# Routing weights broadcast by DMA from DRAM, and the down projection two chunks behind, in two routed feed-forward stages

## The chip, the cores and the metric

The kernel runs on one core of one Trainium2 chip. The metric is device time in microseconds of one execution, the median of several runs. The profile and the trace are of one further execution on the same kind of chip, and have a time of their own.

## What is computed

The program is a stack of twelve blocks on `x` of 64 sequences x 128 tokens x 128 features, in float32: four layers of self attention, cross attention and a feed-forward block, each added to `x`. The change touches the feed-forward blocks of layers 0 and 3, which are mixtures of experts. Cut to what matters, that of layer 3:

```python
scores = sigmoid(x @ gate_weight.T); sc = scores + gate_bias
# two of four groups are kept, then the six best of 32 experts
tw = take_along_axis(scores, topidx); tw = tw / (tw.sum(-1) + 1e-20) * 0.2
g = einsum('th,ehi->tei', x, w_gate); u = einsum('th,ehi->tei', x, w_up)
eo = einsum('tei,eih->teh', silu(g) * u, w_down)
cw = (one_hot(topidx, E) * tw[..., None]).sum(1)
routed = einsum('te,teh->th', cw, eo)
shared = silu(x @ shared_w_gate) * (x @ shared_w_up) @ shared_w_down
# anchor: 16 small experts of width 32, one per token, weight 0.1
out = routed + shared + 0.1 * anchor
```

Layer 0 has the same form with 32 experts of width 64, a shared expert of width 128, the factor 2.5 and no anchors.

## The kernel before

All of `x` stays in SBUF (`core.x`), tokens on the partitions. Each block of the stack is a stage with its own semaphores and buffers; a barrier stands between two stages. Within a stage every engine has its own program, written out by hand, and engines wait for each other by semaphores. `mlp_stage` builds three of the stages: `L0_ffn` (kind `moe0`), `L3_ffn` (kind `moe3`) and `L2_ffn` (kind `plain`, not gated, not changed by this).

A gated stage computes every expert for every token, and multiplies with a routing weight that is zero for experts not chosen. The tokens are cut into 16 tiles of `T` = 4 blocks of 128, so `NT` = 512 columns. The hidden units of all experts together are cut in chunks of 128: `NCHK` is 17 in `L0_ffn` (16 routed chunks with two experts each, one shared) and 21 in `L3_ffn` (16 routed, 4 of anchors with four owners each, one shared). `routed` are all chunks but the last. Four loops stand in the stage, one for each engine, and each runs over the chunks of a tile, two tiles per turn of a hardware loop, with the first and the last tile written out.

PE, for chunk `k` (L2114 to L2142): waits for `hidden_ready` of chunk `k - 2`, which frees the buffers; gate matmul into `gp` (L2123), up matmul into `up` (L2125), each 128 x 512 in float32 from the turned tile `xT`; then the routing weights of the chunk, spread over its 128 hidden units, into `wb` in PSUM (L2132): a matmul of the 0/1 matrix `pick` with the turned weights `rT`. To keep float32 accuracy in bf16 the weights are there as a sum of three bf16 parts, one below the other on the partitions: in one block of 96 rows in `L0_ffn`, in two blocks (96 and 48 rows) in `L3_ffn`. Then a piece of the next tile's preparation, if chunk `k` has one (`prepare`): at `k` = 1 the transposes of the normalised tile (L2097), at 2 the logits (L2102), from 12 on the transposes of the routing weights (L2111), one group of four per block. Last the down projection of chunk `k - 1` into `y` (L2081), which waits for `hidden_ready` of that chunk. The last chunk of a tile is projected in chunk 0 of the next one (`finish`), and before the down projection of chunk 0 PE waits for `y_read`, since there is one `y`.

ACT: for each chunk the SiLU of `gp` into `act_t` (L2058), then its piece of the preparation: normalising (L2023), copying `xT` (L2034) and the logits (L2040), the exponential of the sigmoid in chunk 3 (L2044), and the copy of the turned weights into `rT` (L2048).

DVE: for each chunk `hidden`: `hid = act * up` (L1958), then `hid = hid * wb` (L1960); the shared chunk has the first alone (L1962). Behind it in chunk 0 the residual of the tile before (`x += y`, L1968), in chunks 0 to 3 the statistics of its four blocks (L149 to L153), and in chunks 2 and 4 to 10 the parts 0 to 7 of the next tile's routing (`route_tokens`); part 7 makes the three bf16 parts (L1946 to L1950). Small operations of DVE that depend on each other are chained by a semaphore of its own (`Chain`), and `per` is the number of those links per tile.

SP loads the weights at the start of the stage (L1840 to L1844), `pick` in two or three copies among them, and has nothing to do after.

## Time and profile before

| | us |
|---|---|
| median of 3 runs | 9826.27 (9819.85 to 9827.52) |
| the profiled execution | 9829.28 |
| its span, first to last instruction | 9827.4 |
| mean granted TensorE clock | 0.804 |

Busy time in the span, from the page:

| engine | us | share |
|---|---|---|
| PE (matmul) | 7061.7 | 72% |
| PEld (weight load) | 4772.8 | 49% |
| DVE | 6257.6 | 64% |
| ACT | 4036.9 | 41% |
| POOL | 2096.7 | 21% |

The span is that of the first to the last instruction; 1.9 us of the execution lie around it. The stages run one after another, so a share over the whole span is a mean over stages with different limits, and has to be read stage by stage. The granted clock is given as a share of full speed. A matmul's listed duration reaches into the next one's, since matmuls are pipelined: what one costs is read from the starts.

### The profile page before, as it was taken

Reading aid. Unit: us, or ns where it says so; the run is one execution under the profiler, and the core shown is the slowest. Engines: PE = TensorE matmul, PEld = TensorE weight load, DVE = VectorE, ACT = ScalarE, POOL = GpSimd, SP = SyncE. Lnnn points to the kernel's source line nnn. Section 1 sums busy time; section 2 is a strip of 40 time slices with the busy share of each in tenths; the row PEclk is TensorE's granted clock in tenths of the full one; section 3 lists DMA queues with packets and bytes.
Section 4 is the critical chain, followed back from the end, with each engine's and each line's share of the span. In section 5 each row is a group of like instructions: output and inputs, shape, how many; then the busy total and the mean of one; then the engine's idle time right before and its main releaser. Section 6 shows DMA issues by size and latency. Waiting matters only on the chain. (4 is left out here: it accounts for less than half of the span.)

```text
span 9827.4 us, 171386 instructions
## 1 busy us (share of the span) xinstructions
PE 7061.7 (72%) x53433; PEld 4772.8 (49%) x53433; DVE 6257.6 (64%) x16011; ACT 4036.9 (41%) x11071; POOL 2096.7 (21%) x2888
## 2 busy tenths in 40 slices
PE   6989998999445558956161000877789688889999
PEld 4657775665334446732030000566556477745554
DVE  6765555665666667857866887577478634455655
ACT  5765553332333334443142000477578544422222
POOL 5852220000000002200002664255156300000000
PEclk9989999999555558978575555677899888889999
DMA  1000000000000000000012001000000000000000
GB/s 32 0 8 14 13 13 20 0 0 2 1 0 0 0 0 16 8 6 0 0 40 76 0 0 34 4 0 0 5 3 0 15 0 0 0 22 0 0 0 18
DMA packets 107221, 86.19 MB, mean 9 GB/s; under 512 B 31946, under 2 KB 95888, under 8 KB 105872
## 3 DMA queue, kind: packets, MB, share of 16 engines
q1 hardware_dynamic: 106670, 80.72, 2.8%
q10 hardware_dynamic: 290, 2.59, 0.1%
q8 instruction: 90, 1.47, 0.1%
q14 instruction: 171, 1.40, 0.0%
HBM read 56.53 MB, written 22.54 MB: 8 GB/s over the span
## 5 line engine op out<-in xcount | busy, mean ns | idle before, releaser
L2058 ACT ACTIVATE L_ffn_act<-L_ffn_g 128x512 f32<-128x512 f32 x608 | 363.0, 597 | 1367.4 <-PE L_ffn_u L2125 1346.6
L1958 DVE TENSOR_TENSOR L_ffn_hid<-L_ffn_act,L_ffn_u 128x512 f32<-128x512 f32 x576 | 395.7, 687 | 591.4 <-ACT L_ffn_act L2058 551.9
L2123 PE MATMUL L_ffn_g<-L_ffn_xT,L_ffn_w_g 128*128 128x512 f32 x1344 | 695.0, 599 | 0.9 <-ACT L_ffn_xT L2036 0.9
L2081 PEld LDWEIGHTS L_ffn_y<-L_ffn_w_d,L_ffn_hid 128*128 128x128 f32 x4864 | 604.8, 191 | 184.2 <-issue 112.8
L3429 PE MATMUL L_attn_out_y<-L_attn_out_w_o,L_attn_out_ot 128*128 128x128 f32 x128 | 50.9, 502 | 893.6 <-ACT L_attn_out_ot L3418 893.6
L2081 PE MATMUL L_ffn_y<-L_ffn_w_d,L_ffn_hid 128*128 128x128 f32 x4864 | 676.0, 282 | 18.1 <-DVE L_ffn_hid L1960 16.0
L2125 PE MATMUL L_ffn_u<-L_ffn_xT,L_ffn_w_u 128*128 128x512 f32 x1216 | 621.9, 593 | 0.0
L370 POOL TENSOR_TENSOR L_xattn_xn<-x_all,rstd_all 128x128 f32 (+1 forms) x64 | 25.5, 398 | 2197.3 <-ACT L_xattn_keys L474 2197.3
L3429 PEld LDWEIGHTS L_attn_out_y<-L_attn_out_w_o,L_attn_out_ot 128*128 128x128 f32 x128 | 32.0, 310 | 909.5 <-ACT L_attn_out_ot L3418 895.3
L1960 DVE TENSOR_TENSOR L_ffn_hid<-L_ffn_hid,L_ffn_wb 128x512 f32<-128x512 f32 x576 | 396.0, 687 | 64.8
L3802 PE MATMUL L_attn_ptp<-ident,L_attn_A 128*128 128x128 f32 x512 | 125.6, 427 | 408.8 <-DVE L_attn_A L3635 408.8
L2987 ACT ACTIVATE L_xattn_E<-L_xattn_ring,L_xattn_top 128x128 f32<-128x128 f32 x1024 | 362.8, 377 | 84.2 <-DVE L_xattn_top L2885 82.4
L1537 POOL TENSOR_TENSOR L_attn_probs<-L_attn_probs,L_attn_decay_s 128x512 f32<-128x512 f32 x256 | 324.5, 1278 | 231.3 <-DVE L_attn_probs L1576 231.3
L3328 POOL TENSOR_TENSOR L_attn_rec_state_times_q<-L_attn_rec_S,L_attn_rec_q 128x512 f32<-128x512 f32 x128 | 243.6, 1903 | 610.0 <-issue 424.5
L2125 PEld LDWEIGHTS L_ffn_u<-L_ffn_xT,L_ffn_w_u 128*128 128x128 f32 x1216 | 231.6, 190 | 292.0 <-issue 292.0
L1204 POOL TENSOR_TENSOR L_attn_hrstd<-L_attn_hvar,L_attn_minus_half 128x32 f32<-128x32 f32 x64 | 348.0, 5438 | 89.3 <-DVE L_attn_hvar L1282 89.3
L1615 ACT ACTIVATE L_attn_probs<-L_attn_probs,L_attn_top 128x128 f32<-128x128 f32 x1024 | 324.7, 388 | 19.7 <-DVE L_attn_top L1582 19.5
L3343 ACT ACTIVATE L_attn_rec_k_sq<-L_attn_rec_k_sq 128x1024 f32<-128x1024 f32 x1 | 1.1, 1056 | 795.1 <-DVE L_attn_rec_k_sq L3385 795.1
L3729 ACT ACTIVATE L_attn_E<-L_attn_dist,L_attn_bias,L_attn_slope 128x256 f32<-128x256 f32 x512 | 258.5, 589 | 166.1 <-DVE L_attn_dist L3626 166.1
L2132 PE MATMUL L_ffn_wb<-L_ffn_rT,L_ffn_pick_b 96*128 96x512 bf16 (+1 forms) x896 | 322.0, 384 | 0.0
L3802 PEld LDWEIGHTS L_attn_ptp<-ident,L_attn_A 128*128 128x128 f32 x512 | 103.4, 229 | 418.6 <-DVE L_attn_A L3635 388.9
L3779 PE MATMUL L_attn_op<-L_attn_xn,L_attn_AT 128*128 128x16 f32 x1024 | 230.0, 375 | 90.7 <-ACT L_attn_AT L3737 90.7
(669 smaller groups left out, 19754.9 us busy)
## 6 DMA issues: line engine op xcount, KB each, us to landing
L_xattn_kraw<-in_ctx_slots SPq DMA_DIRECT2D x64, 77.0 KB, 2.3
L_xattn_vmain<-in_ctx SPq DMA_DIRECT2D x128, 32.0 KB
L_xattn_vrest<-in_ctx SPq DMA_DIRECT2D x256, 6.5 KB
L_xattn_rzd<-L_xattn_rz SPq DMA_DIRECT2D x64, 64.0 KB, 1.9
L_attn_scratch_q<-L_attn_in_conv_q SPq DMA_DIRECT2D x16, 256.0 KB, 2.4
L_attn_scratch_k<-L_attn_in_conv_k SPq DMA_DIRECT2D x16, 256.0 KB, 2.8
L_attn_scratch_v<-L_attn_in_conv_v SPq DMA_DIRECT2D x16, 256.0 KB, 3.1
L_attn_rec_k<-L_attn_scratch_k SPq DMA_DIRECT2D x1, 4096.0 KB
```

The lines of the kernel that those rows point to most:

```text
L1204: pool.tensor_tensor(hrstd[e][:, :], hvar[e][:, :], minus_half[:, :], ALU.pow).then_inc(s["hrstd_ready"], 1)
L1537: pool.tensor_tensor(probs[:, at, :], probs[:, at, :], spread(w["decay"][:, :], 1, 4), ALU.mult)\
L1615: last = act.activation(probs[:, at, :], probs[:, at, :], ACT.Exp, bias=top[b[1] % 2][:, at:at + 1])
L1958: chain.link(dve.tensor_tensor(hid[j][:, :], act_t[j][:, :], up[j][:, :], ALU.mult))
L1960: dve.tensor_tensor(hid[j][:, :], hid[j][:, :], wb[j][:, :], ALU.mult).then_inc(s["hidden_ready"], 1)
L2058: act.activation(act_t[j][:, :], gp[j][:, :], ACT.Silu).then_inc(s["act_ready"], 1)
L2081: last = pe.matmul(yp[:, t, :], hid[j][:, t * P:(t + 1) * P], w["w_d"][:, k, :], start=(k == 0 and t == 0), stop=(gated and k == NCHK - 1) ...
L2123: last = pe.matmul(gp[j][:, :], w["w_g"][:, k, :], xT[p][:, :], start=True, stop=True)
L2125: last = pe.matmul(up[j][:, :], w["w_u"][:, k, :], xT[p][:, :], start=True, stop=True)
L2132: last = pe.matmul(wb[j][:, :], pick[0:rows, k, :], rT[p][n][:, :], start=(n == 0), stop=(n == len(BLOCKS) - 1))
L2987: last = act.activation(E[u][:, at, :], ring[j][:, a, k * P:(k + 1) * P], ACT.Exp, bias=top[u][:, at:at + 1], accum_out=z[u][:, at:at + 1])
L3729: last = act.activation(E[j][:, h, :, :], dist[j][:, :, :], ACT.Exp, bias=bias[:, t, h:h + 1], scale=slope[:, t, h:h + 1])
```

## The change

Three things change in the gated stages.

The routing weights no longer go through three bf16 parts and a matmul. `weight` is 128 columns wide and is turned in float32 by one group of four transposes, ACT copies the result into `rT`, and SP stores it in a DRAM scratch of two slots. From there SP issues one load per routed chunk that writes the weights of that chunk's experts, each repeated over its hidden units, into one of `RING` buffers `wb` in SBUF (8 in `L0_ffn`, 10 in `L3_ffn`), each buffer with its own semaphore. SP waits for `hidden_ready` of the chunk that used the buffer before.

The down projection runs two chunks behind the gate and up projections (`BEHIND = 2`), so the last two chunks of a tile are projected in chunks 0 and 1 of the next. The residual moves in front of `hidden` of chunk 1, and the statistics to chunks 1 to 4.

On DVE the first multiplication writes back into `act_t`, ahead of the wait for the down projection, and the second reads `act_t` and `wb`. Part 7 of the routing goes.

```diff
-    PER_BLOCK = min(P // NW, 3)
-    BLOCKS = [range(n, min(n + PER_BLOCK, 3)) for n in range(0, 3, PER_BLOCK)]
+    RING = (NCHK - 1) // 2
+    BEHIND = 2 if gated else 1
...
-        wb = [st.ps(f"wb{j}", [P, NT]) for j in range(2)] if gated else None
+        wb = [st.sb(f"wb{j}", [P, NT]) for j in range(RING)] if gated else None
+        wb_in = [st.sem(f"wb_in{j}") for j in range(RING)] if gated else None
...
+            weight = st.sb("weight", [P, T, P])
+            rT = st.sb("rT", [NW, NT])
+            scratch = nc.dram_tensor(f"{tag}_scratch", [2, NW, NT], F32).ap()
...
+        def owners(k):
+
+            return (2 * k, P // 2) if k < E // 2 else (E + 4 * (k - E // 2), P // 4)
...
-                for n in range(PER_BLOCK):
-                    sp.dma_start(pick_f[n * NW:(n + 1) * NW, :, :], dram[tag + "_pick"]).then_inc(s["loaded"], 16)
...
+            def spread_weights(m):
+                sp.wait_ge(s["rt_ready"], count(m))
+                sp.dma_start(scratch[m[1] % 2, :, :], rT[:, :]).then_inc(s["stored"], 16)
+                sp.wait_ge(s["stored"], count(m, 16, 16))
+                for k in routed:
+                    if k >= RING:
+                        sp.wait_ge(s["hidden_ready"], count(m, NCHK, k - RING + 1))
+                    elif k and not is_first(m):
+                        sp.wait_ge(s["hidden_ready"], count(m, NCHK, RING + k + 1 - NCHK))
+                    first, rows = owners(k)
+                    sp.dma_start(wb[k % RING][:, :], spread(scratch[m[1] % 2, first:first + P // rows, :], 1, rows))\
+                      .then_inc(wb_in[k % RING], 16)
...
-                if part == 7:
-                    for n in range(3):
...
             def hidden(chain, m, k):
                 j = buffer_of(m, k)
                 dve.wait_ge(s["act_ready"], count(m, NCHK, k + 1))
+                if k in routed:
+                    chain.link(dve.tensor_tensor(act_t[j][:, :], act_t[j][:, :], up[j][:, :], ALU.mult))
                 if k >= 2 or not is_first(m):
                     dve.wait_ge(s["down_done"], count(m, NCHK, k - 1))
                 if k in routed:
-                    chain.link(dve.tensor_tensor(hid[j][:, :], act_t[j][:, :], up[j][:, :], ALU.mult))
-                    dve.wait_ge(s["spread_done"], count(m, len(routed), k + 1))
-                    dve.tensor_tensor(hid[j][:, :], hid[j][:, :], wb[j][:, :], ALU.mult).then_inc(s["hidden_ready"], 1)
+                    dve.wait_ge(wb_in[k % RING], count(m, 32, 16 * (k // RING) + 16))
+                    dve.tensor_tensor(hid[j][:, :], act_t[j][:, :], wb[k % RING][:, :], ALU.mult).then_inc(s["hidden_ready"], 1)
...
                 for k in range(NCHK):
+                    if k == BEHIND - 1 and before:
+                        residual(chain, neighbour(m, -1))
                     if gated:
                         hidden(chain, m, k)
-                    if k == 0 and before:
-                        residual(chain, neighbour(m, -1))
-                    if k < T and before:
-                        statistics(chain, neighbour(m, -1), k)
+                    if BEHIND - 1 <= k < BEHIND - 1 + T and before:
+                        statistics(chain, neighbour(m, -1), k - (BEHIND - 1))
...
-                    if k in routed:
-                        if k == 0:
-                            pe.wait_ge(s["rt_ready"], count(m, len(BLOCKS), len(BLOCKS)))
-                        for n, parts in enumerate(BLOCKS):
-                            rows = len(parts) * NW
-                            last = pe.matmul(wb[j][:, :], pick[0:rows, k, :], rT[p][n][:, :], start=(n == 0),
-                                             stop=(n == len(BLOCKS) - 1))
-                        last.then_inc(s["spread_done"], 1)
                     if behind:
                         prepare(neighbour(m, 1), k)
-                    if k == 0 and before:
-                        finish(neighbour(m, -1))
-                    if k == 1 and before:
+                    if k < BEHIND and before:
+                        finish(neighbour(m, -1), NCHK - BEHIND + k)
+                    if k == BEHIND and before:
                         pe.wait_ge(s["y_read"], count(m, 1, 0))
-                    if k:
-                        down(m, k - 1)
+                    if k >= BEHIND:
+                        down(m, k - BEHIND)
```

## Rows read from the trace of the kernel before

**Rows 1.** windows by stage: us, busy time (count) per engine, PEclk, DMA share, GB/s

```profile
1610.00:2428.00 818.00, 803.75 (x3757) 495.96 (x3755) 538.85 (x1794) 250.33 (x422) 0.00 (x0) 1.00 0.00 1
...
3000.00:3680.00 680.00, 351.24 (x1294) 277.99 (x1293) 453.68 (x940) 258.02 (x503) 0.00 (x0) 0.50 0.00 0
...
8655.00:9807.00 1152.00, 1145.32 (x4974) 621.71 (x4972) 670.60 (x2189) 299.44 (x503) 0.00 (x0) 1.00 0.00 0
```

**Rows 2.** transposes L2097, both stages: durations in ns, first and last start

```profile
L2097 PE MATMUL L_ffn_misc<-ident,L_ffn_xn x52: 270/272/273, 1714.7 to 2330.6; 128*128 128x128 f32 x52
...
L2097 PE MATMUL L_ffn_misc<-ident,L_ffn_xn x56: 272/273/333, 8732.4 to 9668.6; 128*128 128x128 f32 x56
```

**Rows 3.** timeline of PE, a chunk of `L0_ffn`: start us, us, engine, line

```profile
2008.48 0.38 PE L2132 MATMUL L_ffn_wb<-L_ffn_rT,L_ffn_pick_b 96*128 96x512 bf16 x1
...
2008.70 1.05 PE L2081 MATMUL L_ffn_y<-L_ffn_w_d,L_ffn_hid 128*128 128x128 f32 x8
...
2009.59 1.02 PE L2123 MATMUL L_ffn_g<-L_ffn_xT,L_ffn_w_g 128*128 128x512 f32 x2
...
2010.45 1.02 PE L2125 MATMUL L_ffn_u<-L_ffn_xT,L_ffn_w_u 128*128 128x512 f32 x2
...
2011.31 0.38 PE L2132 MATMUL L_ffn_wb<-L_ffn_rT,L_ffn_pick_b 96*128 96x512 bf16 x1
```

**Rows 4.** timeline of PE in chunks of `L3_ffn`, with a weight transpose

```profile
9103.00 0.70 PE L2132 MATMUL L_ffn_wb<-L_ffn_rT,L_ffn_pick_b 96*128 96x512 bf16 x2
...
9103.64 1.16 PE L2081 MATMUL L_ffn_y<-L_ffn_w_d,L_ffn_hid 128*128 128x128 f32 x8
...
9106.35 0.70 PE L2132 MATMUL L_ffn_wb<-L_ffn_rT,L_ffn_pick_b 96*128 96x512 bf16 x2
...
9130.81 0.66 PE L2111 MATMUL L_ffn_misc<-ident,L_ffn_route 128*128 128x128 f32 x4
```

**Rows 5.** timeline of DVE, `L3_ffn`: residual, hidden chunks 6 and 10, part 7

```profile
9090.59 0.68 DVE L1968 TENSOR_TENSOR x_all<-x_all,L_ffn_y 128x512 f32 x1
...
9110.52 0.69 DVE L1958 TENSOR_TENSOR L_ffn_hid<-L_ffn_act,L_ffn_u 128x512 f32<-128x512 f32 x1 [0.74 <-ACT L_ffn_act L2058]
...
9125.32 0.69 DVE L1958 TENSOR_TENSOR L_ffn_hid<-L_ffn_act,L_ffn_u 128x512 f32<-128x512 f32 x1 [0.19 <-PE L_ffn_y L2081]
...
9126.73 0.25 DVE L1946 CAST L_ffn_part_b<-L_ffn_weight 128x192 bf16<-128x192 f32 x1
```

**Rows 6.** groups of DVE by line, an operation with both sources in SBUF

```profile
L1971 DVE TENSOR_TENSOR x_all<-x_all,L_ffn_xres 128x512 f32 x14 | 9.7, 692 | 94.3 <-PE L_ffn_y L2089 94.3
```

**Rows 7.** timeline of ACT and DVE in a chunk of `L0_ffn`

```profile
2011.51 0.60 ACT L2058 ACTIVATE L_ffn_act<-L_ffn_g 128x512 f32<-128x512 f32 x1 [2.23 <-PE L_ffn_u L2125]
...
2012.14 0.69 DVE L1958 TENSOR_TENSOR L_ffn_hid<-L_ffn_act,L_ffn_u 128x512 f32<-128x512 f32 x1 [1.33 <-ACT L_ffn_act L2058]
...
2012.95 0.69 DVE L1960 TENSOR_TENSOR L_ffn_hid<-L_ffn_hid,L_ffn_wb 128x512 f32<-128x512 f32 x1
```

**Rows 8.** timeline of SP's queue at the start of `L3_ffn`

```profile
8614.59 1.07 SPq L1844 DMA_DIRECT2D L_ffn_pick<-in_L_ffn_pick  x2
```

**Rows 9.** windows in three transfers: `c_all`, final store, weights of `L0_ffn`

```profile
7788.00:7792.00 4.00, 0.00 (x0) 0.00 (x0) 0.00 (x0) 0.00 (x0) 0.00 (x0) 0.50 0.83 191
...
9815.00:9819.00 4.00, 0.00 (x0) 0.00 (x0) 0.00 (x0) 0.00 (x0) 0.00 (x0) 0.50 1.02 290
...
1576.00:1580.00 4.00, 0.00 (x0) 0.00 (x0) 0.00 (x0) 0.00 (x0) 0.00 (x0) 0.50 1.01 424
```

**Rows 10.** DMA view, 6942.7 to 6944.2 in 40 slices, loads of 2 KB rows

```profile
GB/s 437 382 437 273 437 437 382 437 382 437 382 382 492 328 437 164 382 218 273 218 109 1 0 0 0 0 0 0 0 0 0 0 0 0 0 0 0 0 0 0
```

**Rows 11.** DMA issues: KB each, us from issue to landing, a store in DRAM

```profile
L_attn_scratch_q<-L_attn_in_conv_q SPq DMA_DIRECT2D x16, 256.0 KB, 2.4
```

**Rows 12.** timeline of ACT around the exponential in `L3_ffn`

```profile
9099.86 0.60 ACT L2058 ACTIVATE L_ffn_act<-L_ffn_g 128x512 f32<-128x512 f32 x1 [2.42 <-PE L_ffn_u L2125]
...
9103.39 0.60 ACT L2058 ACTIVATE L_ffn_act<-L_ffn_g 128x512 f32<-128x512 f32 x1
```

More of the change, by code:

```diff
@@ L1806, in mlp_stage @@
             tot = st.sb("tot", [P, T])
[L1807 to L1813 removed]
+            weight = st.sb("weight", [P, T, P])
+            rT = st.sb("rT", [NW, NT])
+            scratch = nc.dram_tensor(f"{tag}_scratch", [2, NW, NT], F32).ap()
             lower = st.sb("lower", [P, EG, EG])
[L1815 removed]
+        n_loads = 16 * (len(w) + (1 if gated else 2))
         block = ctx.enter_context(nc.Block())
@@ L1849, in _ @@
             sp.wait_ge(s["loaded"], n_loads)
+            def spread_weights(m):
[10 more added lines that the diff above has]
+                      .then_inc(wb_in[k % RING], 16)
+            if gated:
+                spread_weights((None, 0))
+                with sp.Fori(0, tiles // 2 - 1) as i:
+                    spread_weights((i, 1))
+                    spread_weights((i, 2))
+                spread_weights((None, tiles - 1))
         @block.vector
@@ L1855, in _ @@
             if gated:
-                for r in route:
-                    once.link(dve.memset(r[:, :, :], 0.0))
-                once.link(dve.tensor_copy(pick[:, :, :], pick_f[:, :, :]))
+                once.link(dve.memset(weight[:, :, :], 0.0))
                 once.link(dve.memset(first8[:, :, :], -1e30))
@@ L1992, in _ @@
             if gated:
-                for part in range(8):
+                for part in range(7):
                     route_tokens(once, (None, 0), part)
             experts(once, (None, 0), before=False)
-            per = ((34 if kind == "moe3" else 24) + len(routed) + 1 if gated else 2) + 3 * T
+            per = ((29 if kind == "moe3" else 19) + len(routed) + 1 if gated else 2) + 3 * T
             with dve.Fori(0, tiles // 2 - 1) as i:
@@ L2044, in prepare @@
                     act.activation(sig[:, :, :], sig[:, :, :], ACT.Exp).then_inc(s["exp_ready"], 1)
-                if gated and R_TURN <= k < R_TURN + len(BLOCKS):
-                    n = k - R_TURN
-                    act.wait_ge(s["rt_done"], count(m, len(BLOCKS), n + 1))
-                    act.activation(rT[m[1] % 2][n][:, :], misc[0:len(BLOCKS[n]) * NW, :], ACT.Copy).then_inc(s["rt_ready"], 1)
+                if k == R_TURN:
+                    act.wait_ge(s["rt_done"], count(m))
+                    act.activation(rT[:, :], misc[0:NW, :], ACT.Copy).then_inc(s["rt_ready"], 1)
             def experts(m, behind=True):
@@ L2083, in down, with finish @@
                 last.then_inc(s["down_done"], 1)
-            def finish(m):
-                down(m, NCHK - 1)
+            def finish(m, k):
+                down(m, k)
+                if k < NCHK - 1:
+                    return
                 if not gated:
@@ L2104, in prepare @@
                     last.then_inc(s["logits_done"], 1)
-                if gated and R_TURN <= k < R_TURN + len(BLOCKS):
-                    n = k - R_TURN
+                if k == R_TURN:
                     pe.wait_ge(s["route_ready"], count(m))
-                    if n:
-                        pe.wait_ge(s["rt_ready"], count(m, len(BLOCKS), n))
                     for t in range(T):
-                        last = pe.transpose(misc[:, t * P:(t + 1) * P], route[n][:, t, :], core.ident[:, :])
+                        last = pe.transpose(misc[:, t * P:(t + 1) * P], weight[:, t, :], core.ident[:, :])
                     last.then_inc(s["rt_done"], 1)
@@ L2150, in _ @@
             experts((None, tiles - 1), behind=False)
-            finish((None, tiles - 1))
+            for k in range(NCHK - BEHIND, NCHK):
+                finish((None, tiles - 1), k)
 MAGIC = 1.5 * 2.0 ** 23
@@ L3916, in chunks_out @@
         return np.concatenate(ws, axis=0).reshape(-1, P, P).transpose(1, 0, 2)
-    def pick(rows, groups):
-        owner = np.concatenate([first + np.arange(n * width) // width for first, n, width in groups])
-        return (np.arange(rows)[:, None] == owner[None, :]).astype(np.float32).reshape(rows, -1, P)
     t = "L3_xattn_"
@@ L3958, in layout @@
     a[t + "w_r"], a[t + "b_r"] = x[t + "gate_w"].T, np.tile(x[t + "gate_bias"], (P, 1))
-    a[t + "pick"] = pick(32, [(0, 32, 64)])
     t = "L3_ffn_"
@@ L3970, in layout @@
     a[t + "w_r"], a[t + "b_r"] = x[t + "gate_weight"].T, np.tile(x[t + "gate_bias"], (P, 1))
-    a[t + "pick"] = pick(48, [(0, 32, 64), (32, 16, 32)])
     t = "L1_ffn_"
```

26 lines of the change are left out of this document (6 added, 20 removed).

## The prediction

> **What bounds the kernel now.** I read the windows by stage first, then the engine timelines inside the two stages that the diff touches, then the DMA view. The change touches only `L0_ffn` (1610 to 2428 us) and `L3_ffn` (8655 to 9807 us). In both, PE is busy 98 to 99% of the time at a granted clock of 1.00, the upper of its two levels (2.4 GHz), while DVE is busy 66% and 58% and the DMA engines do nothing [rows 1]. So TensorE sets the end of both, and the other ten stages keep their time. One tile (17 chunks in the first stage, 21 in the last) takes (2330.3 - 1714.7)/12 = 51.3 us and (9668.3 - 8732.4)/13 = 72.0 us [rows 2]; the last transpose of the group of four starts 0.3 us after its first, which I took off. Inside a chunk the starts of PE's operations give their real cost, since their listed durations overlap. First stage: `wb` 0.22, down 0.89, gate 0.86, up 0.86, together 2.83 us [rows 3]. Last stage: 3.35 us from `wb` to `wb`, of which `wb` takes 0.64 (two matmuls, the second on 48 rows) and the down projection 0.99 [rows 4].
>
> **What is taken off TensorE.** The matmuls of `wb` go: 256 chunks x 0.22 = 56 us in the first stage; 320 chunks x (0.64 + the 0.10 by which the down projection behind it was longer) = 237 us in the last. Of the transposes of routing weights the last stage loses one of two groups of four per tile, 16 groups of which each is listed with 0.66 us [rows 4] and takes about 0.5 of PE's own time, since it overlaps its neighbours: 8 us. Together 301 us of PE time, all of it on the path while PE is the bound. A chunk would then be 2.61 us in both stages.
>
> **What is taken off VectorE.** Part 7 of the routing goes (the split in three bf16 parts), seven operations of about a quarter of a microsecond [rows 5], some 1.7 us per tile. The second multiplication now reads two SBUF tiles and not PSUM: 692 ns for such an operation of the same size [rows 6] against 0.69 us [rows 7], so nothing. The first keeps its price; it only no longer waits for the down projection. Where DVE has slack now this is free.
>
> **What is moved.** With the down projection two chunks behind, PE asks for hidden chunk k-1 before gate k+1. From the start of up: 1.06 us to the activation's start, 0.63 to the first multiplication, 0.81 to the second, 0.75 to its end and the wait [rows 3, 7], so 3.25 us, while PE reaches gate k+1 4.36 us after the start of up k-1 at the new pace. The slack is 1.1 us; before it was 0.86 + 0.22 + 0.89 + 1.72 + 0.22 - 3.25 = 0.7 in the first stage and, with its longer terms, 1.6 in the last. The residual moves in front of hidden chunk 1; it waits for the down projection that PE now issues behind gate and up 1, and takes 0.68 us and its own wait, 0.85, before the multiplications [rows 5], which end 3.3 us after that pair, against the 3.5 us that PE has other work. Nothing there.
>
> **What is added: the DMA stream.** Per tile SP waits for the turned weights, stores them (64 or 96 KB), waits for the landing, and issues 16 or 20 loads of 128 x 2 KB = 256 KB. SP has nothing else to do; an issue costs it about half a microsecond (two in 1.07 us) [rows 8]. 256 KB per 2.61 us is 100 GB/s; all 16 DMA engines move 424 GB/s with long rows [rows 9] and about 410 with rows of 2 KB [rows 10]. So with 16 engines the stream is hidden behind PE, 8 or 10 chunks ahead.
>
> The question is how many engines one such load uses. Its source pattern is 2 rows x 64 repeats x 512 values for a routed chunk and 4 x 32 x 512 for an anchor chunk: the outermost dimension has 2 or 4 steps. The trace of before has one large transfer whose outermost dimension isn't a multiple of 16, the load of `c_all` over 77 partitions: it holds 191 GB/s, where the final store, also in runs of 512 B but over 128 partitions, holds 290 [rows 9]. The ratio is 0.66, and 11, the largest divisor of 77 up to 16, over 16 is 0.69. I read this as a transfer being cut evenly along its outermost dimension, one cut per engine. Then a routed load runs on 2 engines and an anchor load on 4, always the same ones as I take it (were they other ones each time, it would be the first rival), and the ring of buffers can't help, since its loads queue one behind another. This is the forecast's mechanism.
>
> The Trainium skill (DMA: Bandwidth & Descriptors, section "Why a DMA increments its semaphore by 16 and not by 1") has the same cut as a rule: an engine count that divides the slowest dimension of both patterns, at most 16. Its section "Rules for kernel authors" adds that an outermost dimension of c < 16, a zero-stride one among them, confines the transfer to c engines. By that rule the sum is the one below; without it, if the cut followed the 128 destination partitions alone, it would be that of the first rival. The 0.66 of `c_all` agrees with it.
>
> **The sum.** One engine moves 410/16 = 25.6 GB/s [rows 10]. A routed load takes 262144 B / 51.2 GB/s = 5.12 us, an anchor load 2.56. Ends: 424/16 gives 4.95 [rows 9], and 290/16 = 18.1 GB/s, the rate of short runs, gives 7.24. Per tile there is one hole: the store stands in the same queue behind the loads still open, must land, and only then can the first load of the next tile be issued. A landing in DRAM takes 2.4 us from its issue [rows 11], and the first data of the next load need an issue and a start, at most as long again; between 0 (if other loads were still open) and 4.8 us, taken at 3, as both steps are there but the store's issue is hidden behind the open loads. First stage: 16 x 5.12 + 3 = 84.9 us a tile, x 16 = 1359, against 818: +541. Last stage: 16 x 5.12 + 4 x 2.56 + 3 = 95.2, x 16 = 1523, against 1152: +371. TensorE's 301 us no longer count; they are idle time.
>
> One term is unknown: PE would be busy 52 to 60% of the time at full clock. A stage with PE busy 52% ran at a granted clock of 0.50, the lower level (1.2 GHz) [rows 1]. At that level a chunk is 5.2 us, about the pace of the loads, so it costs little in routed chunks, but 2.7 us in each of 5 faster chunks of the last stage's tile. Between 0 and 16 x 13 = 210 us; I take 40, since the ring lets PE catch up whenever the clock is high. The prologue loses the loads of `pick` (0.8 and 1 MB, about 2 us each) and gains a store and a load: nothing in sum.
>
> The profiled execution took 9829.3 us, 3 us over the median. 9829 + 541 + 371 + 40 = 10,781; forecast **10,780 us**. Its own range: 4.95 us per load, no hole, no clock term is 16 x 79.2 + 16 x 89.1 = 2693 against 1970, so 10,550, and I go to 10,400 for engines that are a little faster alone than together; 7.24 us per load is 16 x 118.8 + 16 x 133.3 = 4034, so 11,890, taken to 11,950.
>
> **Rivals.** *Sixteen engines.* The loads are cut by the destination's partitions and hide. For it: the destination has 128, and every load of 128 partitions in the trace is fast. Against it: `c_all`. Then VectorE becomes a second bound in chunks 4 to 10. In the last stage it works without a pause for 14.8 us from hidden chunk 6 to hidden chunk 10 [rows 5], where PE would want 4 x 2.61 = 10.4: 4.4 us behind. The exponential's two table loads put 3.53 us between two activations [rows 12], 0.9 over the pace; chunk 4, with 4.1 us of work once the statistics shift into it, adds 1.5, and chunk 5 0.2. Of these 7.0 us 1.1 is slack: 5.9 us of waits per tile. PE alone needs 21 x 2.61 + 1.9 for the transposes and logits = 56.7, so 62.6 us against 72.0: -150 us. First stage the same way: 17 x 2.61 + 2.1 = 46.5, and 3.9 - 1.1 = 2.8 behind (its chunks 6 to 9 are lighter by 3.1), 49.3 against 51.3: -32 us. That gives **9,645 us**. This is the rival on the other side: it decides once a load lands in under 2.6 us, that is from four engines up for the routed loads.
>
> *The clock is the bound.* PE stays at 1.2 GHz for both stages: 17 x 5.22 + 4.2 = 93 us and 21 x 5.22 + 3.8 = 113 us a tile, +670 and +656: **11,155 us**. For it: the stage at 52% and 0.50. Against: at that clock PE would be busy without a pause, and busy stages run at 1.00.
>
> *Short-run rate.* Two engines at 18.1 GB/s each: **11,890 us**. Against: rows of 2 KB moved 410.
>
> **How the numbers follow.** Forecast 0.60, slow clock 0.12, short-run rate 0.08, sixteen engines 0.18, something else 0.02. The range 10,400 to 11,950 holds the first three, 0.80; the fast case stays out with its 0.18. A measurement here can tell 0.2% from no change. Faster 0.18, within 0.2% 0.01, slower 0.81.
>
> **What would show it.** Right: loads of `wb` that start 5 us apart, a DMA share near 2/16 = 0.12 at about 50 GB/s in both stages, the second multiplication (not the first) waiting for a DMA, PE busy some 55 to 65%, tiles of about 85 and 95 us, and in the four anchor chunks a pace of 2.6 us. Wrong: about 100 GB/s at a chunk of 2.6 us, with PE waiting for `hid` in chunks 7 to 12 only. If loads start 7 us apart the rate was off; if PE is full at 0.50, it was the clock.

## The result, and the profile after

| | before | after |
|---|---|---|
| median | 9825.32 us (4 runs, 9819.85 to 9827.52) | 10850.79 us (4 runs, 10822.16 to 10856.85) |
| ratio | | 1.1039 (95% interval 1.1019 to 1.1059) |
| profiled execution | 9829.28 us | 10822.16 us |

The changed kernel is 1025 us slower. Its page (span, busy time, slices, the first DMA queue, the chain that ended last, the group of the second multiplication):

```profile
span 10820.4 us, 169657 instructions
...
PE 7212.5 (67%) x52410; PEld 4892.7 (45%) x52473; DVE 6186.4 (57%) x15784; ACT 4021.7 (37%) x11055; POOL 2100.8 (19%) x2888
...
PEclk9989998888855555997676555777999888888888
DMA  0000001111100000000002000000000000111111
GB/s 29 0 11 14 13 25 49 49 49 49 49 7 0 0 0 10 8 8 2 0 24 82 0 0 31 3 0 4 2 0 14 0 0 15 51 55 55 53 55 65
...
q1 hardware_dynamic: 183198, 232.57, 6.3%
...
DMA 12%; PE 2%; DVE 1%; SPq 0%; ACT 0%; issue 0%; DVEq 0%
...
L1969 DVE TENSOR_TENSOR L_ffn_hid<-L_ffn_act,L_ffn_wb 128x512 f32<-128x512 f32 x576 | 398.7, 692 | 1615.9 <-DMA L_ffn_wb<-L_ffn_scratch 1251.1
```

The slices show both stages at once: slices 7 to 11 and the last six have a DMA digit of 1 and a flat 49 to 55 GB/s (65 in the last slice, with the final store in it), and PE's digits there have gone down to 6 and 7. The chain that ended last is 12% of `wb<-scratch`, 1300 us in transfers, where before it had none. Before the second multiplication (L1969) VectorE now sits idle 1251 us in total for that transfer.

The windows of the two stages, in the columns of rows 1:

```profile
1605.00:3010.00 1405.00, 972.69 (x3492) 571.32 (x3492) 505.38 (x1683) 244.19 (x415) 0.00 (x0) 0.87 0.13 49
9216.00:10795.00 1579.00, 1150.86 (x4235) 677.20 (x4236) 631.99 (x2079) 281.61 (x478) 0.00 (x0) 0.88 0.15 54
```

PE busy 69 and 73% (98 and 99% in [rows 1]), granted clock 0.87 and 0.88 (1.00), DMA share 0.13 and 0.15. Two engines of sixteen are 0.125, and the anchor chunks of the last stage lift its share. From the start of their own weight loads to those of the next stage, or to the final store, the stages took 862.4 and 1200.3 us before, 1451.5 and 1629.6 after: +589 and +429, 1018 us. The rest of the program was 25 us shorter in this execution, which no step explains.

The transposes at the start of each tile, as in [rows 2], first stage and last stage:

```profile
L2107 PE MATMUL L_ffn_misc<-ident,L_ffn_xn x56: 272/272/273, 1693.1 to 2837.8; 128*128 128x128 f32 x56
```

```profile
L2107 PE MATMUL L_ffn_misc<-ident,L_ffn_xn x56: 272/273/273, 9315.6 to 10602.7; 128*128 128x128 f32 x56
```

56 matmuls are 14 tiles, and the last one of a group of four starts 0.3 us after the first, so (2837.5 - 1693.1)/13 = 88.0 us and (10602.4 - 9315.6)/13 = 99.0 us per tile, against 51.3 and 72.0.

The longest waits in the first stage (us in total, times, longest):

```profile
DVE L_ffn_hid L1969 <- DMA L_ffn_wb<-L_ffn_scratch: 622.7, 194, 4.7
...
PE L_ffn_g L2130 <- DVE L_ffn_hid L1969: 423.8, 243, 2.8
DVE L_ffn_hid L1969 <- PE L_ffn_y L2089: 179.6, 57, 4.1
```

The timeline of some chunks there; idle time and its releaser stand in brackets:

```profile
2028.00 0.69 DVE L1969 TENSOR_TENSOR L_ffn_hid<-L_ffn_act,L_ffn_wb 128x512 f32<-128x512 f32 x1 [4.05 <-DMA L_ffn_wb<-L_ffn_scratch]
...
2033.36 0.69 DVE L1969 TENSOR_TENSOR L_ffn_hid<-L_ffn_act,L_ffn_wb 128x512 f32<-128x512 f32 x1 [4.06 <-PE L_ffn_y L2089]
...
2038.69 0.69 DVE L1969 TENSOR_TENSOR L_ffn_hid<-L_ffn_act,L_ffn_wb 128x512 f32<-128x512 f32 x1 [4.04 <-DMA L_ffn_wb<-L_ffn_scratch]
...
2051.80 0.69 DVE L1969 TENSOR_TENSOR L_ffn_hid<-L_ffn_act,L_ffn_wb 128x512 f32<-128x512 f32 x1 [3.08 <-DMA L_ffn_wb<-L_ffn_scratch]
...
2052.55 1.75 PE L2130 MATMUL L_ffn_g<-L_ffn_xT,L_ffn_w_g 128*128 128x512 f32 x2 [1.70 <-DVE L_ffn_hid L1969]
...
2057.14 0.69 DVE L1969 TENSOR_TENSOR L_ffn_hid<-L_ffn_act,L_ffn_wb 128x512 f32<-128x512 f32 x1 [3.08 <-PE L_ffn_y L2089]
...
2057.89 1.12 PE L2130 MATMUL L_ffn_g<-L_ffn_xT,L_ffn_w_g 128*128 128x512 f32 x2 [0.78 <-DVE L_ffn_hid L1969]
```

Hidden chunks start 5.3 us apart (2028.00, 2033.36, 2038.69, and again 2051.80, 2057.14; between them stand those of the shared chunk and of the next tile's start). Each gate matmul comes right behind a second multiplication. At 2033.36 and 2057.14 the releaser is put down as PE's down projection, but by the code such a multiplication waits for the down projection of two chunks before, and for 2033.36 that one had ended by 2026.3. The load was the wait there too: in the trace's DMA packets the ends of the loads stand at 2027.39, 2032.74 and 2038.09, 5.35 us apart, and each multiplication starts 0.6 us behind one. The same holds for 52 of the 58 waits in this stage that are put down to PE: they end 0.5 to 0.7 us behind a load, so most of the 179.6 us belong to the loads as well. The gate pair of 1.75 us in place of 1.12 is TensorE partly at its lower level: from 2052.5 to 2057.1 the granted clock has a mean of 0.63.

SP's queue shows the same from the side of the issuer (one line of ACT between, the copy that makes the store's data), and the tile view has its shortest, median and longest issue in ns:

```profile
2013.55 8.91 SPq L1860 DMA_DIRECT2D L_ffn_wb<-L_ffn_scratch  x2
...
2015.22 0.57 ACT L2056 ACTIVATE L_ffn_rT<-L_ffn_misc 32x512 f32<-32x512 f32 x1
...
2022.98 6.88 SPq L1852 DMA_DIRECT2D L_ffn_scratch<-L_ffn_rT  x1
...
2038.77 73.57 SPq L1860 DMA_DIRECT2D L_ffn_wb<-L_ffn_scratch  x16
2112.45 5.13 SPq L1852 DMA_DIRECT2D L_ffn_scratch<-L_ffn_rT  x1
```

```profile
L1860 SPq DMA_DIRECT2D L_ffn_wb<-L_ffn_scratch x576: 487/5156/7783, 1597.4 to 10779.5; - x192
```

An issue takes 5156 ns at the median where I had half a microsecond: SP stands at the instruction until the transfers ahead have moved on. It had nothing else to do but the store. That one could have gone at 2015.8, when ACT had made its data, but SP stood in its loads until 2022.5, and then took 6.88 us for the store itself. The DMA view from 2028 to 2048, 0.5 us a slice, shows the hole while the store lands: two spikes of 102 and 111 GB/s, then, as the loads run out, a slice of 25, three of zero and one of 41. The spikes hold 57 KB over the loads' 49 GB/s, fourteen sixteenths of the store's 64 KB. The store landed only at 2038.8, behind the last load; as I read it, its other two sixteenths stood on the two engines that had the loads before them.

```profile
GB/s 49 49 49 49 102 111 49 49 49 49 49 45 53 45 53 45 49 49 45 49 25 0 0 0 41 53 53 49 49 70 53 49 49 41 33 33 49 49 49 57
```

### The profile page after: what moved, and what is told of

It reads as the page before. It is cut to its first block and busy times, and to the rows that moved or that the text cites. A ratio compares the mean times of both kernels' runs of the same rounds, so it can differ in the third digit from the quotient of the medians.

```text
span 10820.4 us, 169657 instructions
## 1 busy us (share of the span) xinstructions
PE 7212.5 (67%) x52410; PEld 4892.7 (45%) x52473; DVE 6186.4 (57%) x15784; ACT 4021.7 (37%) x11055; POOL 2100.8 (19%) x2888
## 5 line engine op out<-in xcount | busy, mean ns | idle before, releaser
L2130 PE MATMUL L_ffn_g<-L_ffn_xT,L_ffn_w_g 128*128 128x512 f32 x1344 | 891.8, 751 | 865.8 <-DVE L_ffn_hid L1969 864.6
L1969 DVE TENSOR_TENSOR L_ffn_hid<-L_ffn_act,L_ffn_wb 128x512 f32<-128x512 f32 x576 | 398.7, 692 | 1615.9 <-DMA L_ffn_wb<-L_ffn_scratch 1251.1
L2089 PEld LDWEIGHTS L_ffn_y<-L_ffn_w_d,L_ffn_hid 128*128 128x128 f32 x4864 | 712.6, 212 | 345.3 <-issue 340.2
L2132 PE MATMUL L_ffn_u<-L_ffn_xT,L_ffn_w_u 128*128 128x512 f32 x1216 | 796.3, 744 | 0.0
L2130 PEld LDWEIGHTS L_ffn_g<-L_ffn_xT,L_ffn_w_g 128*128 128x128 f32 x1344 | 224.3, 209 | 968.8 <-DVE L_ffn_hid L1969 960.0
L370 POOL TENSOR_TENSOR L_xattn_xn<-x_all,rstd_all 128x128 f32 (+1 forms) x64 | 25.6, 401 | 2786.8 <-ACT L_xattn_keys L474 2786.8
L1964 DVE TENSOR_TENSOR L_ffn_act<-L_ffn_act,L_ffn_u 128x512 f32<-128x512 f32 x576 | 394.3, 685 | 178.1 <-ACT L_ffn_act L2066 132.7
L2132 PEld LDWEIGHTS L_ffn_u<-L_ffn_xT,L_ffn_w_u 128*128 128x128 f32 x1216 | 286.5, 236 | 382.7 <-issue 382.7
L1304 ACT ACTIVATE L_attn_probs<-L_attn_scores,L_attn_top 128x128 f32<-128x128 f32 x1024 | 293.5, 382 | 1.2
```

Source lines behind the costliest of these rows:

```text
L1304: last = act.activation(probs[:, at, :], src, ACT.Exp, bias=top[e][:, at:at + 1])
L1964: chain.link(dve.tensor_tensor(act_t[j][:, :], act_t[j][:, :], up[j][:, :], ALU.mult))
L1969: dve.tensor_tensor(hid[j][:, :], act_t[j][:, :], wb[k % RING][:, :], ALU.mult).then_inc(s["hidden_ready"], 1)
L2089: last = pe.matmul(yp[:, t, :], hid[j][:, t * P:(t + 1) * P], w["w_d"][:, k, :], start=(k == 0 and t == 0), stop=(gated and k == NCHK - 1) ...
L2130: last = pe.matmul(gp[j][:, :], w["w_g"][:, k, :], xT[p][:, :], start=True, stop=True)
L2132: last = pe.matmul(up[j][:, :], w["w_u"][:, k, :], xT[p][:, :], start=True, stop=True)
```

## The experiments

### How many engines a load uses

Three kernels bring the same bytes to the same buffers, and change the source pattern's outermost dimension from 2 (4 for anchors) to 64 (32), to 4 (8) and to 16 (32). The first also cuts the destination into pieces of 64 (32) partitions; the other two leave it at 128.

One load per owner:

```diff
-                    sp.dma_start(wb[k % RING][:, :], spread(scratch[m[1] % 2, first:first + P // rows, :], 1, rows))\
-                      .then_inc(wb_in[k % RING], 16)
+                    for o in range(P // rows):
+                        sp.dma_start(wb[k % RING][o * rows:(o + 1) * rows, :],
+                                     scratch[m[1] % 2, first + o:first + o + 1, :].broadcast_to([rows, NT]))\
+                          .then_inc(wb_in[k % RING], 16)
...
-                    dve.wait_ge(wb_in[k % RING], count(m, 32, 16 * (k // RING) + 16))
+                    uses = [16 * P // owners(c)[1] for c in routed if c % RING == k % RING]
+                    dve.wait_ge(wb_in[k % RING], count(m, sum(uses), sum(uses[:k // RING + 1])))
```

> The changed kernel with one load per owner of hidden units instead of one per chunk: each reads one row of the scratch, repeated over 64 (or 32) partitions, so no pattern has an outermost dimension of 2 or 4. Bytes, rows read and destination are the same. Theory (a load is cut along its outermost dimension, 2 of 16 engines for a routed chunk): the outermost dimension is now 64 or 32, all 16 engines work, loads hide, VectorE and TensorE are the bound: 9645 us (9600 to 9720), about 100 GB/s in both stages. Rival (reading the same 2 KB of DRAM 64 times over is what is slow, whatever the number of engines): 24.5 GB/s per row stays, 10,850 us.

Measured: 9587.08 us (9579.45 to 9589.98), ratio to the kernel before 0.9755 (0.9737 to 0.9773), 13 us under the range expected. The same 64 reads of the same 2 KB row now hide: VectorE waits 3.7 us for them in both stages together. Windows of both stages, then one line of the issues, then the waits of TensorE in the first and in the last stage:

```profile
1605.00:2380.00 775.00, 743.01 (x3495) 476.30 (x3493) 520.01 (x1705) 246.34 (x419) 0.00 (x0) 1.00 0.28 88
8605.00:9555.00 950.00, 899.59 (x4161) 572.16 (x4162) 628.49 (x2030) 274.93 (x468) 0.00 (x0) 1.00 0.28 86
```

```profile
L1861 SPq DMA_DIRECT2D L_ffn_wb<-L_ffn_scratch x1280: 302/533/1383, 1601.5 to 9527.7; - x183
```

```profile
PE L_ffn_g L2133 <- DVE L_ffn_hid L1972: 24.2, 29, 0.9
```

```profile
PE L_ffn_g L2133 <- DVE L_ffn_hid L1972: 50.7, 44, 1.4
```

The DMA engines move 88 and 86 GB/s, not 49 and 54, the clock is back at 1.00, and an issue takes half a microsecond. What TensorE still waits for is the hidden chunk, 24 and 51 us: VectorE's burst, as the first rival had it.

Rows stored twice, and eight times (`R` = 2 and 8):

```diff
-            scratch = nc.dram_tensor(f"{tag}_scratch", [2, NW, NT], F32).ap()
+            scratch = nc.dram_tensor(f"{tag}_scratch", [2, NW, R, NT], F32).ap()
...
-                sp.dma_start(scratch[m[1] % 2, :, :], rT[:, :]).then_inc(s["stored"], 16)
+                sp.dma_start(scratch[m[1] % 2, :, :, :], spread(rT[:, :], 1, R)).then_inc(s["stored"], 16)
...
-                    sp.dma_start(wb[k % RING][:, :], spread(scratch[m[1] % 2, first:first + P // rows, :], 1, rows))\
+                    sp.dma_start(wb[k % RING][:, :], spread(scratch[m[1] % 2, first:first + P // rows, :, :].rearrange("o r t -> (o r) t"), 1, rows // R))\
```

> The changed kernel with every row of the weights stored twice in the scratch, one below the other, and still one load per chunk: its source pattern is 4 rows x 32 repeats (8 x 16 for anchors). Theory (engines by the outermost dimension): 4 engines for a routed chunk, 8 for an anchor one, 5.35/2 = 2.7 us and 1.35 us per load. A tile of L0_ffn is then 16 x 2.7 + 2 = 45 us of loads against 49 us of TensorE and VectorE, one of L3_ffn 51 against 62.6: loads just hide, 9645 to 9750 us. Rival (slow by the repeats of one row): half the repeats per row but the same reads of one page, between 10,000 and 10,850 us.

> The changed kernel with every row of the weights stored eight times in the scratch: source pattern 16 rows x 8 repeats (32 x 4 for anchors), one load per chunk, the store eight times larger (512 or 768 KB per tile). Theory: 16 engines, loads of about 0.7 us, 9645 us (9600 to 9720), the same as with a load per owner within 0.3%; the larger store costs 2 us of the DMA engines per tile, hidden. Rival (repeats of one row are slow): faster than the changed kernel, but behind the load per owner or equal only by chance.

Measured: 9629.25 us (9617.22 to 9637.76) with two, ratio 0.9796 (0.9775 to 0.9816); 9599.89 us (9594.35 to 9608.89) with eight, ratio 0.9767 (0.9748 to 0.9787). The first lies 16 us under its expected range, the second at the low end of it. Rows of `R` = 2, the issues and the idle time of DVE that a load ended:

```profile
L1860 SPq DMA_DIRECT2D L_ffn_wb<-L_ffn_scratch x576: 507/589/5352, 1604.1 to 9575.5; - x192
...
  DMA L_ffn_wb<-L_ffn_scratch: 14.5, 10
```

With four engines the loads just hide: 14.5 us of waits for them are left in both stages together, against 1251, and a median issue is 589 ns. One step from 2 to 4 rows in the outermost dimension is worth 1220 us; the next ones to 16 and 64 add 29 and 13. Where the loads hide, the time no longer tells the number of engines, but the trace's DMA packets do: each load ends in packets of 4 B, which I take as one for each engine used. In the changed kernel the window of the first stage holds 750, which is 2 for each of 255 loads and 16 for each of 15 stores (one of each landed ahead of it). For `R` = 2 the window 1605 to 2390 holds 1264, which is 4 for each of 256 loads and 16 for each of 15 stores; for `R` = 8 it holds 4352, which is 16 for each of 256 loads and of 16 stores. So the engines that a load uses follow its source pattern's outermost dimension, and the repeats of one row are not what made it slow.

### The hole between two tiles

The store issued by ACT, behind the copy that makes its data:

```diff
-                sp.wait_ge(s["rt_ready"], count(m))
-                sp.dma_start(scratch[m[1] % 2, :, :], rT[:, :]).then_inc(s["stored"], 16)
...
                     act.activation(rT[:, :], misc[0:NW, :], ACT.Copy).then_inc(s["rt_ready"], 1)
+                    act.wait_ge(s["rt_ready"], count(m))
+                    act.dma_start(scratch[m[1] % 2, :, :], rT[:, :]).then_inc(s["stored"], 16)
```

> The changed kernel with the store of the turned weights issued by ACT on its own queue right behind their copy, no longer by SP behind the open loads. The first loads of the next tile can then be issued before the last ones of this tile have landed. Theory (the loads are the bound, and a tile is 16 x 5.35 us, plus 4 x 2.7 in L3_ffn, plus a hole of about 2 us while the store lands): the hole closes, 32 tiles x 2 us = 64 us less, 10,790 us (10,750 to 10,820). Rival (the hole isn't on the path, since the shared chunk covers it): no change, 10,850 us.

Measured: 10767.27 us (10762.18 to 10778.51), ratio to the kernel before 1.0956 (1.0934 to 1.0978), 84 us less than the changed kernel where 64 were expected, and inside the expected range. Its transposes, first stage and last stage:

```profile
L2107 PE MATMUL L_ffn_misc<-ident,L_ffn_xn x52: 272/273/273, 1706.6 to 2734.6; 128*128 128x128 f32 x52
```

```profile
L2107 PE MATMUL L_ffn_misc<-ident,L_ffn_xn x52: 272/272/273, 9301.6 to 10459.2; 128*128 128x128 f32 x52
```

52 matmuls are 13 tiles: (2734.3 - 1706.6)/12 = 85.6 us and (10458.9 - 9301.6)/12 = 96.4 us, 2.4 and 2.6 us less per tile. 85.6 is 16 x 5.35, and 96.4 leaves 10.8 for four anchor loads, 2.7 each. With nothing but loads in them, the tiles give the price of a load: 262144 B in 5.35 us on two engines, 24.5 GB/s for each.

### Whether TensorE's clock costs anything

This kernel leaves out three of the four matmuls of every down projection but those of a tile's first and last chunk, so its output lacks them:

```diff
-                for t in range(T):
+                for t in range(1 if gated and 0 < k < NCHK - 1 else T):
                     last = pe.matmul(yp[:, t, :], hid[j][:, t * P:(t + 1) * P], w["w_d"][:, k, :],
```

> The changed kernel with three of the four matmuls of the down projection left out in all chunks but the first and the last of a tile (their hidden units are missing from the output): TensorE loses 15 x 0.67 = 10 us per tile of L0_ffn and 19 x 0.67 = 13 us of L3_ffn. Theory (the loads on two engines are the only bound, TensorE idles and its clock costs nothing): no change, 10,850 us within 0.3%. Rival (part of the 1,000 us is TensorE at its lower clock, since it idles): TensorE has less to do at either clock, so that part shrinks, by 40 us or more.

Measured: 10842.12 us (10830.43 to 10848.59), ratio to the kernel before 1.1026 (1.1007 to 1.1044), 9 us or 0.1% under the changed kernel, within their spread (10822.16 to 10856.85 there); the 40 us or more of the rival are not there. Its windows inside the two stages:

```profile
2000.00:2500.00 500.00, 313.74 (x750) 153.33 (x749) 180.64 (x600) 89.19 (x154) 0.00 (x0) 0.81 0.13 49
9500.00:10500.00 1000.00, 648.81 (x1552) 319.60 (x1552) 406.72 (x1364) 182.96 (x312) 0.00 (x0) 0.82 0.15 54
```

TensorE is busy 63 and 65%, at a clock of 0.81 and 0.82, and the transfers go on at 49 and 54 GB/s. Its clock and its work cost nothing that can be seen here, as long as it waits for loads.

### The other half of the change alone

The kernel before, with its matmuls for `wb`, and from the change only the order: the residual in front of hidden chunk 1, the first multiplication into `act_t`, and

```diff
-                    if k == 0 and before:
-                        finish(neighbour(m, -1))
-                    if k == 1 and before:
+                    if k < BEHIND and before:
+                        finish(neighbour(m, -1), NCHK - BEHIND + k)
+                    if k == BEHIND and before:
                         pe.wait_ge(s["y_read"], count(m, 1, 0))
-                    if k:
-                        down(m, k - 1)
+                    if k >= BEHIND:
+                        down(m, k - BEHIND)
```

> The kernel before with the second half of the change alone: down projection two chunks behind, residual and statistics moved, the first multiplication into act_t; the weights still come from the matmuls in PSUM. Theory (it only gives the hidden chunk 0.9 us more time before TensorE asks for it): the waits of TensorE for hidden chunks (11 + 5 us) and for y_read go, 10 to 25 us less, 9810 us. Rival (the residual in front of hidden chunk 1 delays TensorE once per tile): 32 tiles x 0.5 us or more, 9840 us or slower.

Measured: 9823.58 us (9814.12 to 9828.85), ratio 0.9992 (0.9982 to 1.0002). The interval goes from 18 us faster to 2 us slower, so neither the low end of the 10 to 25 us nor no gain at all is excluded; a loss of 16 us is. The waits that should have gone went only in part: in the first stage TensorE waits 8.9 us for hidden chunks where it waited 11.0, in the last none where it waited 5.0. From the kernel before, then two lines from this one:

```profile
PE L_ffn_y L2081 <- DVE L_ffn_hid L1960: 11.0, 15, 0.8
```

```profile
DVE x_all L1970 <- PE L_ffn_y L2083: 30.7, 16, 2.4
...
PE L_ffn_g L2127 <- DVE L_ffn_hid L1962: 8.9, 14, 0.6
```

The 30.7 us in which the residual waits for the down projection are DVE's idle time, which costs nothing here. From weight loads to weight loads the two stages took 856.4 and 1195.9 us in this profile, 10 us less than before; one profile on each side makes that a hint and no more.

The reverse, the kernel with rows stored eight times and `BEHIND = 1`:

> The changed kernel with rows stored eight times (16 engines per load) and the down projection one chunk behind as in the kernel before. Theory: the slack of a hidden chunk falls from 1.1 us to 0.2 us, once per burst of routing work on VectorE; two bursts a tile, 32 tiles, some 30 to 60 us slower than with two behind (9600 us): 9630 to 9660. Rival (one behind is as good, as VectorE's work over the burst sets the time either way): 9600 us.

Measured: 9647.06 us (9642.99 to 9653.52), ratio 0.9815 (0.9799 to 0.9831). That is 47 us slower than with two behind (9599.89). So the order is worth nothing clear of the noise in the kernel with matmuls and 47 us once loads replace them. The size fits the cause expected, a slack of 0.2 us in a chunk of 2.61 us, but that cause is shown only in part: TensorE's waits for hidden chunks are 46.8 and 57.6 us in the two stages, against 34.6 and 50.7 with two behind, 19 us of the 47.

### Two queues

Does a load always run on the same two engines? The loads of the second half of each tile go to GpSimd's queue, patterns as they were, with semaphores of their own (a small GpSimd operation carries the waits):

```diff
-                for k in routed:
-                    if k >= RING:
-                        sp.wait_ge(s["hidden_ready"], count(m, NCHK, k - RING + 1))
-                    elif k and not is_first(m):
+                for k in routed[:RING]:
+                    if k and not is_first(m):
...
+            for k in routed[RING:]:
+                pool.wait_ge(s["hidden_ready"], count(m, NCHK, k - RING + 1))
+                turn(k - RING + 1)
+                first, rows = owners(k)
+                pool.dma_start(wb[k % RING][:, :], spread(scratch[m[1] % 2, first:first + P // rows, :], 1, rows))\
+                    .then_inc(wb_late[k % RING], 16)
```

> The changed kernel with the same loads and patterns (outermost dimension 2 or 4), but those of chunks 8 and up (L0_ffn) or 10 and up (L3_ffn) issued by GpSimd on its own queue. Theory with the assumption of the prediction (a load always runs on the same two engines): the two queues share them, 49 GB/s in all, no change, 10,850 us. Rival (which engines a load takes depends on the queue or the turn): the two streams run side by side, up to 98 GB/s, and a tile needs 8 or 10 loads of 5.35 us in each; what is left is the wait for the first loads of a tile, which can't start before the weights are turned at chunk 12: 9650 to 10,000 us.

Measured: 10063.76 us (10048.28 to 10077.46), ratio 1.0242 (1.0221 to 1.0262): 787 us less than the changed kernel, 64 us over the top of the rival's range. VectorE still waits 495 us for loads in both stages together. The DMA view from 1900 to 2000 us of its first stage (2.5 us a slice, packets and share of 16 engines by queue, and the landing of one load):

```profile
GB/s 101 98 86 98 100 53 38 49 46 0 26 38 51 37 55 52 49 51 73 125 135 73 48 70 98 88 102 93 95 102 91 49 38 51 38 0 26 44 48 41
...
q0 software_dynamic: 6153, 3.18, 11.0%
q1 hardware_dynamic: 1606, 3.17, 8.7%
...
L_ffn_wb<-L_ffn_scratch POOLq DMA_DIRECT2D x11, 256.0 KB, 7.8
L_ffn_scratch<-L_ffn_rT SPq DMA_DIRECT2D x2, 64.0 KB, 1.6
```

Long stretches lie at about 49 GB/s, one stream, or at 91 to 102, two streams. So the two queues don't share one pair of engines. The two slices of 125 and 135 GB/s (1947.5 to 1952.5), behind three GpSimd issues at 1941.1, 1944.6 and 1946.9, have more than two streams in them. Their packets by queue:

```profile
q0 software_dynamic: 536, 0.57, 33.9%
q1 hardware_dynamic: 39, 0.08, 4.5%
```

GpSimd's loads move 0.57 MB in 5 us, 114 GB/s, so they don't all run on one pair either, and SP's load falls to 16 GB/s beside them, as it would if they took its two engines in their turn. The assumption of the prediction holds within SP's queue only.

### What is left in the fast version

The kernel with a load per owner, and the routing in other chunks:

```diff
-        X_TURN, LOGITS, EXP, ROUTE, R_TURN = (1, 2, 3, 4, 12) if gated else (2, None, None, None, None)
+        X_TURN, LOGITS, EXP = (1, 2, 3) if gated else (2, None, None)
+        ROUTE, R_TURN = {"moe0": ((5, 6, 7, 9, 10, 11), 13), "moe3": ((5, 7, 9, 11, 12, 13), 15), "plain": (None, None)}[kind]
...
-                    if gated and behind and ROUTE <= k < ROUTE + 6:
-                        route_tokens(chain, neighbour(m, 1), 1 + k - ROUTE)
+                    if gated and behind and k in ROUTE:
+                        route_tokens(chain, neighbour(m, 1), 1 + ROUTE.index(k))
```

> The kernel with one load per owner (9587 us) and the six parts of the next tile's routing spread over more chunks: 5, 6, 7, 9, 10, 11 in L0_ffn and 5, 7, 9, 11, 12, 13 in L3_ffn in place of 4 to 9, the turn of the weights at chunk 13 and 15. Theory (what is left over TensorE's own time is VectorE's burst in chunks 4 to 9; TensorE waits 24 and 51 us for hidden chunks): half of it or more goes, 9530 to 9560 us. Rival (those waits come from the exponential and its table loads in chunk 3, which stays): 9580 us.

Measured: 9513.53 us (9506.50 to 9522.85), ratio to the kernel before 0.9679 (0.9662 to 0.9695), 16 us under the expected range. It beats both kernels: 312 us or 3.2% under the one before. Transposes in the first and in the last stage, and TensorE's waits for hidden chunks in each:

```profile
L2111 PE MATMUL L_ffn_misc<-ident,L_ffn_xn x52: 272/273/273, 1660.3 to 2229.4; 128*128 128x128 f32 x52
```

```profile
L2111 PE MATMUL L_ffn_misc<-ident,L_ffn_xn x52: 272/273/273, 8685.6 to 9378.1; 128*128 128x128 f32 x52
```

```profile
PE L_ffn_g L2134 <- DVE L_ffn_hid L1973: 13.2, 16, 0.9
```

```profile
PE L_ffn_g L2134 <- DVE L_ffn_hid L1973: 6.8, 16, 1.0
```

The tiles take (2229.1 - 1660.3)/12 = 47.4 us and (9377.8 - 8685.6)/12 = 57.7 us, 0.9 and 1.0 us over the 46.5 and 56.7 that the prediction gave TensorE alone. Of 74 us gained, the waits account for 55: they went from 24 and 51 us to 13 and 7. The other 19 no row shown here explains. The exponential, which stayed in chunk 3, was not the cause of the 55.

The same spread in the kernel before, with its seven parts in chunks 5, 6, 7, 9, 10, 11, 12 and 5, 7, 9, 11, 12, 13, 14 and its first turn at 14 and 16:

> The kernel before (weights by matmul, one chunk behind) with the seven parts of the routing spread over chunks 5, 6, 7, 9, 10, 11, 12 in L0_ffn and 5, 7, 9, 11, 12, 13, 14 in L3_ffn, the turn of the weights at 14 and 16. Theory (the burst costs only what TensorE waits for hidden chunks, 11 + 5 us, while the chunk is 2.8 and 3.35 us long): 10 to 16 us less, 9812 us. Rival (the spread is worth the 73 us it gave in the kernel with one load per owner, wherever it is applied): 9755 us.

Measured: 9811.85 us (9799.81 to 9834.10), ratio 0.9991 (0.9981 to 1.0001): 19 us faster to 1 us slower. The rival's 73 us are excluded, the 10 to 16 us are neither shown nor excluded; in its profile the two stages take 854.2 and 1194.6 us, 14 less than before, again one profile against one. VectorE's burst is worth spreading for more than that only when the chunk gets shorter.

## Why the prediction was right

It forecast 10,780 us (10,400 to 11,950), and 10,850.79 was measured. Step by step:

- **The bound before.** TensorE in both stages, the other ten untouched. Held: the two stages grew by 1018 us and the rest of the program shrank by 25, which makes up the 993 us between the profiled executions.
- **What a load uses.** Two engines for a routed chunk, four for an anchor one, read from the 191 against 290 GB/s of [rows 9]. Shown by the windows (share 0.13, 49 GB/s), by the runs with an outermost dimension of 4, 16 and 64, and by the 4 B packets. The premise was weaker than the prediction made it: the `c_all` row has a DMA share of 0.83 beside its 191 GB/s, where eleven engines of sixteen would be 0.69, and the prediction passed over that. The Trainium skill (DMA: Bandwidth & Descriptors, "Why a DMA increments its semaphore by 16 and not by 1") has the count as the largest up to 16 that divides the slowest dimensions of both patterns; the times with 2, 4, 16 and 64 agree with it, as does the price of an anchor load, half that of a routed one.
- **The price of a load.** 5.12 us from 25.6 GB/s per engine; measured 5.35 and 2.7, 24.5 GB/s. This is the term that was mis-sized most: 32 x 16 x 0.23 = 118 us and 16 x 4 x 0.14 = 9 us. It lies inside the ends taken (4.95 and 7.24).
- **The hole.** 3 us taken, 2.4 and 2.6 measured by closing it: 32 x 0.5 = 16 us too many. That the store sits behind open loads is shown by its issue of 6.88 us and by its landing 15.8 us after that issue began.
- **The clock.** 40 us taken, nothing measured. The mean fell to 0.87 and 0.88, not to 0.50, and a chunk at a mean of 0.62, 4.6 us from the gate at 2028.75 to the end of its down projection, still fits between two loads 5.35 us apart.
- **Together.** 912 + 118 + 9 - 16 = 1023, against 1018 in the stages. That the forecast came within 0.7% is in part luck: the loads were taken 127 us too cheap, and 16 of the hole and 40 of the clock, which nothing bears out, made up for nearly half of it.
- **An issue of half a microsecond.** Wrong: 5.16 us, since SP stands until earlier transfers move on. For the loads themselves it cost nothing. For the store it may have a part in the hole, beside its place in the queue; the run with the store on ACT takes it out of both at once, so the two are not told apart.
- **Always the same two engines.** Right for SP's queue, wrong as a general statement: loads on a second queue ran beside them.
- **PE busy 55 to 65%.** It was 69 and 73%, since part of its work ran at the lower level: a gate matmul is listed with 751 ns on average over the program, against 599 before.
- **What is moved.** No row shows a cost of the residual or of the order in the changed kernel, where TensorE waits for loads; alone they were not run in it. With matmuls for `wb` the run lies between 18 us faster and 2 us slower, with fast loads they give 47 us.
- **The rival of sixteen engines.** It wasn't what happened, but a load per owner is that case: 9587 us, where 9645 was worked out. The waits per tile were overstated: 5.9 and 2.8 us, and TensorE waited 51/16 = 3.2 and 24/16 = 1.5. The place was right, as the spread shows.

The other two rivals fell: neither of the two stages ran at 0.50, and short runs' 18.1 GB/s wasn't the rate.

## What to carry to other kernels

Before a transfer is called hidden, look at the outermost dimension of its source pattern as it stands in the code, not at its bytes: a broadcast of two rows to 128 partitions ran on two of sixteen DMA engines and took 5.35 us for 256 KB, and the same bytes as one load per row cost half a microsecond of issue each and hid. A DMA share that stands at 0.13 is the sign of it, with bandwidth flat, an issue as long as the transfer, and the consumer waiting for a load that was issued many chunks ahead. A deeper ring should not help then, since the loads themselves set the pace (argued, not run). And an engine freed by such a move shows its full gain only after the next bound, here VectorE's burst, is spread: 238 us came with the loads that hide (the new order of the down projection included), another 74 with the spread.

## What the runs showed that was not expected

- The issue instruction on SP lasted as long as the transfers ahead of it, 5156 ns at the median against 533 with a load per owner: it seems that the queue holds few loads of this kind, as the last issue of a tile ended at 2112.3 and the store behind it had landed by 2126.7, 14 us or 2.7 loads later.
- A load issued by GpSimd landed in 7.8 us from its issue (median) and used more packets, 6153 for 3.18 MB against 1606 for 3.17 MB on SP's queue; 5443 packets of the two queues are under 512 B, so its mean of 517 B is not the size of a data packet. Beside SP's stream the two queues moved 91 to 102 GB/s in all, and up to 135 where several GpSimd loads were open.
- Part of a store can stand behind a load of two engines while the rest of it is done: fourteen sixteenths went out at 2030 to 2031, the landing came at 2038.8.
- The rest of the program, which none of these edits touches, differed by up to 25 us between two profiled executions. Differences of that size between single profiles are not to be read.
